# Interleaving one step of an attention kernel singly on the matrix engine

## The chip, the cores and the metric

The kernel runs on one core of one Trainium2 chip. The metric is the device time of one execution in microseconds; the time of the kernel before is the median of three runs. The engines of the core are named as the profile names them: PE is the matrix engine (PEld its weight loads), DVE the vector engine, ACT the scalar engine, POOL the general engine, SP the one that issues DMAs.

## The reference

Four layers work on x (16 batches of 100 rows, 128 wide) with a context of 16 batches of 1444 rows. Layers 1 to 3 begin with a 16-head attention of the normalised x over the context, and that is the part that the change touches:

```python
x = x + _L1_xattn_ref(_layernorm(x), ctx_1024, ctx_1024, ...)   # L2, L3 alike, other weights
q = (query @ Wq.T + bq).reshape(N, Lq, HEADS, HEAD_DIM)
k = (key @ Wk.T + bk).reshape(N, Lk, HEADS, HEAD_DIM)
v = (value @ Wv.T + bv).reshape(N, Lk, HEADS, HEAD_DIM)
score = jax.nn.softmax(jnp.einsum('nqhd,nkhd->nhqk', q, k) * scale, axis=-1)
out = jnp.einsum('nhqk,nkhd->nqhd', score, v).reshape(N, Lq, E)
return out @ Wo.T + bo
```

The feed-forward parts and layer 0 are the same in both kernels.

## The kernel before

`attention_phase` runs once for each of the three layers. It works in 64 **steps**, one for each batch b and each group g of four heads (g = 0 to 3). PE, DVE, ACT and POOL each run their own list of instructions for a step, written out by hand and in order; semaphores hold them together, so an instruction that waits holds up all that is queued behind it on its engine. A loop runs over two batches (eight steps) at a time, and the last two batches are written out behind it. On PE one step s consists of:

- **score pairs** 0 to 5 (`score_pair`, L766): two tiles of 128 context rows (the last has 36) against the 4 x 100 queries. ACT then exponentiates a pair in one instruction (`exponential`, L1062). Two pairs of banks take turns, so pair j waits for the exponential of pair j - 2.
- **maxima** 0 to 11 (`row_max`, `max_chunk`, L741): the scores of a later step in pieces of 484 or 476 columns, for nothing but their maximum. DVE reduces each (`max_reduce`, L931). Two banks take turns, so maximum k waits for the reduction of maximum k - 2 (`max_done`). Maxima 0 to 5 finish the set of step s + 1, maxima 6 to 11 begin that of step s + 2. With maximum 5 come the `heads` (L797), which sum the heads of the step before; DVE normalises them (`normalise`, L945 and L947) after maximum 5 has been written and before it reduces it.
- **attends** (`attend_pairs`, L786): the exponentials times the values, two pairs at a time, three times in a step.
- **extra** work in slots 1, 5 and 9: for g = 1 and 2 a **value block** (`value_use`, L720; two tiles of V of the next batch), for g = 3 and 0 a **K chunk** (`key_chunk`, L705 to L707, a quarter of K of a later batch; g = 3 has chunks 0 and 1 in slots 5 and 9, g = 0 chunks 2 and 3 in slots 1 and 5). For g = 3 slot 1 is the projection of a finished batch (`project`, L813). For a K chunk ACT writes a rounded half (`key_high`, L1020) and then DVE the remainder (`key_low`, L925); for a value block ACT copies it (`values`, L1031). The next chunk waits for the key_low before it, because both use one bank.
- one **shift** (L748): the negated maxima of step s + 1 (`negmax`, L938 on DVE) are transposed, copied by ACT and spread by POOL into the operand of the next step's scores.

The steps with g = 0 and 3 are called K steps below, those with g = 1 and 2 V steps.

The order in a step of PE is, with S for a score pair, M for a maximum, X for an extra, A for an attend and H for the heads: S0 M0 X1 S1 M1 M2 A M3 S2 M4 X5 S3 H M5 M6 A M7 shift S4 M8 X9 S5 M9 M10 A M11. When a batch begins a transpose (`turn`, L804) stands ahead of S5 in g = 0.

On DVE, key_low of slot k follows reduction k. On ACT the exponential of pair j is at place t = 2j + 1, and key_high or values of slot k are at place k + 1, behind the exponential of pair 0, 2 or 4.

Of the kernel before, what the change touches and what calls it, by code (L numbers as in the profile page):

```python
# [552 lines left out]
def attention_phase(nc, m, layer, w, scale):  # L553
# [3 lines left out]
    PAIRS = KT // 2  # L557

    AV_GROUPS = {1: (4, 5), 3: (0, 1), 5: (2, 3)}
# [5 lines left out]
    with ExitStack() as ctx:  # L565
# [45 lines left out]
        block = ctx.enter_context(nc.Block())  # L611

        QUERY_PAIR, SHIFT_PAIR, TURN_PAIR = 0, 4, 5

        K_SLOTS = {NG - 1: {5: 0, 9: 1}, 0: {1: 2, 5: 3}}
        V_SLOTS = {1: {1: 0, 5: 1, 9: 2}, 2: {1: 3, 5: 4, 9: 5}}
# [29 lines left out]
        def is_step(s):  # L648

            return not isinstance(s, int) or s < NG * B  # L650

        def is_batch(b):
            return not isinstance(b, int) or b < B
# [35 lines left out]
        def _(pe):  # L689
# [54 lines left out]
            def shift(s, first=False):  # L744
                pe.wait_ge(negmax_ready, s + 1)
                if not first:
                    pe.wait_ge(shift_sb, s)
                nc.tensor.transpose(p_shift, nm[:], m.ident[0:S, 0:S]).then_inc(negmax_T, 1)  # L748

            def score_pair(par, g, s, b, j, ahead):  # L750
                if j == 0:
                    pe.wait_ge(shift_rows, s + 1)
                pe.wait_ge(probs_ready, PAIRS * (s + 1) + j - 1)
                if j == QUERY_PAIR + 2 and is_step(s + 2):
                    pe.wait_ge(q_sb, s + 3)
                if j == QUERY_PAIR and is_step(s + 2):
                    _, g2, s2, b2 = ahead(2)
                    query(g2, s2, b2)
                if j == SHIFT_PAIR and is_step(s + 1):
                    shift(s + 1)  # L760
                if j == TURN_PAIR and g == 0:
                    turn(par, s)
                for i in range(2):
                    t = 2 * j + i
                    n = tile_rows(t)
                    mm = nc.tensor.matmul(sc[0:n, 2 * (j % 2) + i, 0:GQ], T[0:SROWS, par, g, t * P:t * P + n],  # L766
                                          R[0:SROWS, g, :, :].rearrange("p h s -> p (h s)"), start=True, stop=True)
                mm.then_inc(score_psum, 1)

            def attend_pairs(par, g, s, b, pairs):  # L770
                if pairs[0] == 0:
                    pe.wait_ge(v_done, VU * (b + 1))
                    pe.wait_ge(acc_sb, s + 1)
                pe.wait_ge(probs_ready, PAIRS * (s + 1) + pairs[-1] + 1)
                for j in pairs:
                    mm = pair_products(par, g, j, start=(j == 0), stop=(j == PAIRS - 1))
                mm.then_inc(av_done, len(pairs))
# [23 lines left out]
            def turn(par, s):  # L801

                pe.wait_ge(attn_part, s + 2)
                nc.tensor.transpose(p_attnT, attn[:, 1 - par, :, :, :, :].rearrange("s g p i d -> s (g p i d)"),  # L804
                                    m.ident[0:S, 0:S]).then_inc(attnT_psum, 1)
# [65 lines left out]
            def step(par, g, s, b):  # L871
                def ahead(n):

                    over = (g + n) // NG
                    return (par + over) % 2, (g + n) % NG, s + n, b + over

                def row_max(k):

                    if k < CH // 2 and is_step(s + 1):
                        max_chunk(*ahead(1), k + CH // 2, with_heads=s if k == HEADS_SLOT else None)  # L880
                    elif k >= CH // 2 and is_step(s + 2):
                        max_chunk(*ahead(2), k - CH // 2)
                    elif k == HEADS_SLOT:
                        heads(s)

                def extra(k):

                    if g == NG - 1 and k == OUT_SLOT:
                        project(b)
                    if k in K_SLOTS.get(g, {}):  # L890
                        if g < NG - 1 and is_batch(b + 1):
                            key_chunk(1 - par, b + 1, K_SLOTS[g][k])
                        elif g == NG - 1 and is_batch(b + 2):
                            key_chunk(par, b + 2, K_SLOTS[g][k])
                    if k in V_SLOTS.get(g, {}) and is_batch(b + 1):
                        value_use(1 - par, b + 1, V_SLOTS[g][k])

                for j in range(0, PAIRS, 2):
                    score_pair(par, g, s, b, j, ahead)
                    row_max(2 * j)  # L900
                    for k in range(2 * j, 2 * j + 4):
                        extra(k)
                    score_pair(par, g, s, b, j + 1, ahead)
                    row_max(2 * j + 1)
                    row_max(2 * j + 2)
                    attend_pairs(*(ahead(-1) if j == 0 else (par, g, s, b)), AV_GROUPS[j + 1])
                    row_max(2 * j + 3)

            fori_steps(pe, step)
            attend_pairs(1, NG - 1, NG * B - 1, B - 1, AV_HELD)  # L910
# [6 lines left out]
        def _(dve):  # L917
# [69 lines left out]
            def step(par, g, s, b):  # L987
                for k in range(CH):
                    if k == HEADS_SLOT:
                        if is_step(s + 1):  # L990
                            dve.wait_ge(max_psum, CH * (s + 1) + k + CH // 2 + 1)
                        normalise(par if g else 1 - par, (g - 1) % NG, s)
                    if k < CH // 2 and is_step(s + 1):
                        max_reduce((g + 1) % 2, s + 1, k + CH // 2)
                    elif k >= CH // 2 and is_step(s + 2):
                        max_reduce(g % 2, s + 2, k - CH // 2)
                    if k == CH // 2 - 1 and is_step(s + 1):
                        negmax((g + 1) % 2, s + 1)
                    if k in K_SLOTS.get(g, {}):
                        chunk = K_SLOTS[g][k]  # L1000
                        if g < NG - 1 and is_batch(b + 1):
                            key_low(1 - par, b + 1, chunk)
                        elif g == NG - 1 and is_batch(b + 2):
                            key_low(par, b + 2, chunk)
                    if g == NG - 1 and k == OUT_SLOT + 1:
                        add(b)
# [6 lines left out]
        def _(act):  # L1013
# [14 lines left out]
            def values(par, b, u, bank=kv):  # L1028
                act.wait_ge(v_psum, VU * b + u + 1)
                if u < VU - 1:  # L1030
                    act.activation(vaug[:, par, 2 * u:2 * u + 2, :, 0:2 * HD],  # L1031
                                   bank[:, 0:2 * D].rearrange("p (t h d) -> p t h d", t=2, d=2 * HD), ACT.Copy)\
                       .then_inc(v_done, 1)
                    return

                act.activation(vaug[:, par, KT - 2, :, 0:2 * HD],
                               bank[:, 0:D].rearrange("p (h d) -> p h d", d=2 * HD), ACT.Copy)
                act.activation(vaug[0:TAIL, par, KT - 1, :, 0:2 * HD],
                               bank[0:TAIL, D:2 * D].rearrange("p (h d) -> p h d", d=2 * HD), ACT.Copy)\
                   .then_inc(v_done, 1)  # L1040
# [8 lines left out]
            def shift(s, first=False):  # L1049
                act.wait_ge(negmax_T, s + 1)  # L1050
                if not first:
                    act.wait_ge(shift_rows, s)
                act.activation(ms[KROWS:SROWS, :], p_shift[KROWS:SROWS, :], ACT.Copy).then_inc(shift_sb, 1)  # L1053
# [43 lines left out]
            def step(par, g, s, b):  # L1097
                for t in range(KT):
                    if t % 2:
                        exponential(g, s, b, t // 2)  # L1100
                    if t == 2 and is_step(s + 2):
                        query((g + 2) % NG, s + 2)
                    if t == 4:
                        sums(s)
                    if t - 1 in K_SLOTS.get(g, {}):
                        chunk = K_SLOTS[g][t - 1]
                        if g < NG - 1 and is_batch(b + 1):
                            key_high(1 - par, b + 1, chunk)
                        elif g == NG - 1 and is_batch(b + 2):
                            key_high(par, b + 2, chunk)  # L1110
                    if t - 1 in V_SLOTS.get(g, {}) and is_batch(b + 1):
                        values(1 - par, b + 1, V_SLOTS[g][t - 1])
                    if t in C_SLOTS[g] and is_batch(b + 2):
                        context_high(par, b + 2, C_SLOTS[g][t])

# [1195 lines left out]
```

## Time and profile before

| what | before |
|---|---|
| median of 3 runs | 2807.82 us (2805.99 to 2809.11) |
| the profiled execution | 2806.82 us, its span 2805.0 us |
| PE busy | 2529.1 us (90%) |
| PE weight loads busy | 1775.4 us (63%) |
| DVE busy | 2130.5 us (76%) |
| ACT busy | 1657.8 us (59%) |
| POOL busy | 691.1 us (25%) |

The span runs from the first to the last instruction. The profiled execution is 1.8 us longer than its span and 1.0 us below the median. Matmuls overlap in the records: each is shown for longer than the time until the next can start, so start to start is what a place in the order costs.

### The profile page before, as it was taken

How to read it: one execution, taken by the hardware profiler on the slowest of the kernel's cores; microseconds unless marked ns; L12 is line 12 of the kernel's file. 1: busy time of each engine (PE TensorE's matmuls, PEld its weight loads, DVE VectorE, ACT ScalarE, POOL GpSimd, SP SyncE). 2: the span in 40 equal slices, each digit the busy share in tenths (PEclk: the TensorE clock that was granted, in tenths of full speed). 3: DMA queues.
4: the chain of work that ended last, by engine and by line, in shares of the span. 5: the costliest groups of instructions: out<-in, count | busy, mean ns of one | idle time of the engine just before them, and what ended most of it. 6: DMA issues, size and time to landing. Idle time of an engine off the chain costs nothing. (4 is left out here: it accounts for less than half of the span.)

```text
span 2805.0 us, 63430 instructions
## 1 busy us (share of the span) xinstructions
PE 2529.1 (90%) x19829; PEld 1775.4 (63%) x19829; DVE 2130.5 (76%) x4399; ACT 1657.8 (59%) x3296; POOL 691.1 (25%) x892
## 2 busy tenths in 40 slices
PE   5975899999999956999999999798999999999798
PEld 3652566666666534666666666495666666666698
DVE  4458788788788678787887888677788788788676
ACT  2420566666666523666666666524666666666687
POOL 2000332332332101323323322253232233232000
PEclk9979899999999957999999999798999999999899
DMA  5610332332332202322322322103233233231100
GB/s 154 211 55 0 88 75 61 77 74 59 78 74 48 53 3 46 75 71 67 74 68 69 74 67 71 39 0 78 54 84 74 53 84 74 53 74 33 70 1 13
DMA packets 69679, 180.42 MB, mean 64 GB/s; under 512 B 14233, under 2 KB 41229, under 8 KB 69101
## 3 DMA queue, kind: packets, MB, share of 16 engines
q1 hardware_dynamic: 69584, 179.23, 26.0%
q8 instruction: 51, 0.84, 0.1%
q14 instruction: 44, 0.35, 0.0%
HBM read 71.34 MB, written 0.82 MB: 26 GB/s over the span
## 5 line engine op out<-in xcount | busy, mean ns | idle before, releaser
L931 DVE TENSOR_REDUCE attn_mx<-attn_pmax 100x1 f32<-100x484 f32 x2268 | 1423.9, 655 | 242.9 <-PE attn_pmax L741 215.6
L1062 ACT ACTIVATE attn_pbuf<-attn_sc 128x800 f32<-128x800 f32 x1152 | 961.8, 838 | 333.6 <-PE attn_sc L766 314.9
L741 PE MATMUL attn_pmax<-attn_T,attn_R 96*100 96x484 f32 x2268 | 881.1, 422 | 53.9 <-DVE attn_mx L931 45.9
L766 PE MATMUL attn_sc<-attn_R,attn_T 100*128 100x400 f32 (+1 forms) x2304 | 672.6, 374 | 0.3
L741 PEld LDWEIGHTS attn_pmax<-attn_T,attn_R 96*100 96x100 f32 x2268 | 360.3, 165 | 393.8 <-DVE attn_mx L931 329.5
L786 PE MATMUL attn_acc<-attn_pbuf,all_vaug 128*32 128x200 f32 x9288 | 516.3, 339 | 2.0 <-ACT attn_pbuf L1062 1.4
L786 PEld LDWEIGHTS attn_acc<-attn_pbuf,all_vaug 128*32 128x32 f32 x9288 | 241.5, 109 | 225.5 <-issue 169.2
L766 PEld LDWEIGHTS attn_sc<-attn_R,attn_T 100*128 100x128 f32 (+1 forms) x2304 | 361.9, 185 | 19.9 <-issue 10.7
L1134 POOL TENSOR_TENSOR attn_R<-attn_ms,all_mask 4x400 fp32r<-4x400 f32 x192 | 163.5, 852 | 474.0 <-ACT attn_ms L1053 474.0
L1126 POOL TENSOR_TENSOR attn_hl<-attn_qb,attn_hl 32x100 fp32r<-32x100 f32 x192 | 76.4, 398 | 751.1 <-ACT attn_hl L1047 750.9
L1053 ACT ACTIVATE attn_ms<-attn_sc 4x100 f32<-4x100 f32 x192 | 47.3, 246 | 302.6 <-PE attn_sc L766 295.9
L1140 POOL TENSOR_TENSOR attn_clo<-all_cT,attn_chi 128x362 fp32r<-128x362 f32 (+1 forms) x174 | 166.9, 959 | 199.3 <-ACT attn_chi L1026 199.1
L720 PEld LDWEIGHTS attn_kv<-all_L_WvT,all_cT 128*128 128x128 f32 (+1 forms) x1104 | 164.6, 186 | 16.9
L720 PE MATMUL attn_kv<-all_L_WvT,all_cT 128*128 128x128 f32 (+1 forms) x1104 | 174.5, 277 | 0.0
L1128 POOL TENSOR_TENSOR attn_R<-attn_hl,all_mask 96x400 fp32r<-96x400 f32 x192 | 163.4, 851 | 15.1
L945 DVE RECIPROCAL attn_rden<-attn_pmax 100x4 f32<-100x4 f32 x195 | 35.6, 183 | 156.0 <-PE attn_pmax L741 136.0
L1020 ACT ACTIVATE attn_khi<-attn_kv,all_L_bk 128x362 fp32r<-128x362 f32 (+1 forms) x180 | 100.7, 559 | 54.1 <-PE attn_kv L696 30.6
L925 DVE SCALAR_TENSOR_TENSOR attn_klo<-attn_kv,all_L_bk,attn_khi 128x362 fp32r<-128x362 f32 (+1 forms) x180 | 105.9, 589 | 9.2 <-issue 9.2
L2095 DVE TENSOR_TENSOR ffn_h_lo<-ffn_s,ffn_h_hi 128x400 fp32r<-128x400 f32 x128 | 72.4, 573 | 48.5 <-ACT ffn_h_hi L2006 46.5
L797 PEld LDWEIGHTS attn_pmax<-all_sel,attn_osb 128*100 128x100 f32 x780 | 97.8, 167 | 7.2 <-ACT attn_osb L1068 2.5
L1031 ACT ACTIVATE all_vaug<-attn_kv 128x256 f32<-128x256 f32 x231 | 87.6, 379 | 6.2 <-PE attn_kv L720 6.2
L797 PE MATMUL attn_pmax<-all_sel,attn_osb 128*100 128x18 f32 x780 | 87.8, 227 | 1.4 <-ACT attn_osb L1068 1.4
(342 smaller groups left out, 3142.2 us busy)
## 6 DMA issues: line engine op xcount, KB each, us to landing
attn_T<-attn_khi SPq DMA_DIRECT2D x384, 180.5 KB, 3.8
all_cT<-in_ctxT SPq DMA_DIRECT2D x64, 722.0 KB, 4.2
attn_T<-attn_klo SPq DMA_DIRECT2D x192, 180.5 KB, 3.9
bidaf_cN<-in_ctx SPq DMA_DIRECT2D x16, 704.0 KB
ffn_w<-in_L_fc1T SPq DMA_DIRECT2D x1, 2048.0 KB, 8.1
ffn_w<-in_L_fc2T SPq DMA_DIRECT2D x1, 2048.0 KB, 13.1
ffn_bias<-in_L_bias SPq DMA_DIRECT2D x1, 1024.0 KB
all_X<-in_x SPq DMA_DIRECT2D x1, 800.0 KB
```

The costliest lines, as they stand in the source:

```text
L720: mm = nc.tensor.matmul(bank[0:n, j * D:(j + 1) * D], cT[:, par, t * P:t * P + n], w["WvT"][:], start=True, stop=True)
L741: nc.tensor.matmul(pmax[0:S, k % 2, 0:MC[c]], R[0:KROWS, g, h, :], T[0:KROWS, par, g, at:at + MC[c]], start=True, stop=True).then_inc(max_ ...
L766: mm = nc.tensor.matmul(sc[0:n, 2 * (j % 2) + i, 0:GQ], T[0:SROWS, par, g, t * P:t * P + n], R[0:SROWS, g, :, :].rearrange("p h s -> p (h ...
L786: mm = nc.tensor.matmul(acc[q:q + QUAD, 0:2 * S], vaug[:, par, t, 2 * g + p, :], pbuf[:, place(g, j), i, p * 2 * S:(p + 1) * 2 * S], start ...
L797: mm = nc.tensor.matmul(p_heads[:, 18 * i:18 * (i + 1)], osb[:, i * S:(i + 1) * S], m.sel[:, i, :], start=True, stop=True)
L925: dve.scalar_tensor_tensor(out=klo[:, par, cols], in0=bank[:, 0:key_rows(c)], scalar=w["bk"][:, 0:1], in1=khi[:, par, cols], op0=ALU.add, ...
L931: dve.tensor_reduce(mx[:, sp, h, c:c + 1], pmax[0:S, k % 2, 0:MC[c]], AX.X, ALU.max)\
L1020: act.activation(khi[:, par, key_cols(c)], bank[:, 0:key_rows(c)], ACT.Identity, bias=w["bk"][:, 0:1])\
L1062: act.activation(pbuf[:, place(g, j), :, :], sc[:, 2 * (j % 2):2 * (j % 2) + 2, 0:GQ], ACT.Exp)\
L1128: pool.tensor_tensor(R[0:KROWS, g, :, :], hl[:].unsqueeze(1).to_broadcast([KROWS, HG, S]), m.mask[0:KROWS, :].unsqueeze(2).to_broadcast([K ...
L1134: pool.tensor_tensor(R[KROWS:SROWS, g, :, :], ms[KROWS:SROWS, :].unsqueeze(1).to_broadcast([HG, HG, S]), m.mask[KROWS:SROWS, :].unsqueeze( ...
L1140: pool.tensor_tensor(clo[:, c, 0:key_rows(c)], cT[:, par, key_cols(c)], chi[:, c, 0:key_rows(c)], ALU.subtract)\
```

## The change

PE's order in the first half of a step is written out singly. Against the order above, M1 moves ahead of S1; X5 moves ahead of M4 and S2; and H with M5 moves ahead of S3. It is now: S0 M0 X1 M1 S1 M2 A M3 X5 M4 S2 H M5 S3 M6 A M7 shift S4 M8 X9 S5 M9 M10 A M11. From M6 on it is as before; the shift is issued from the step and not from `score_pair`, behind the same wait. On ACT, key_high and values of slot 1 move ahead of the query copies, those of slot 5 ahead of the exponential of pair 2 (and of the context copy that stands there), those of slot 9 stay. On DVE, key_low of slot 5 moves from behind reduction 5 to behind reduction 4, that of slot 9 from behind reduction 9 to behind reduction 10. Instructions, banks and buffers are the same.

```diff
+        LOW_AT = {1: 1, 5: 4, 9: 10}
+        HIGH_AT = {1: 1, 5: 4, 9: 9}
...
-                if j == SHIFT_PAIR and is_step(s + 1):
-                    shift(s + 1)
...
-                for j in range(0, PAIRS, 2):
-                    score_pair(par, g, s, b, j, ahead)
-                    row_max(2 * j)
-                    for k in range(2 * j, 2 * j + 4):
-                        extra(k)
-                    score_pair(par, g, s, b, j + 1, ahead)
-                    row_max(2 * j + 1)
-                    row_max(2 * j + 2)
-                    attend_pairs(*(ahead(-1) if j == 0 else (par, g, s, b)), AV_GROUPS[j + 1])
-                    row_max(2 * j + 3)
+                score_pair(par, g, s, b, 0, ahead)
+                row_max(0)
+                extra(1)
+                row_max(1)
+                score_pair(par, g, s, b, 1, ahead)
+                row_max(2)
+                attend_pairs(*ahead(-1), AV_GROUPS[1])
+                row_max(3)
+                extra(5)
+                row_max(4)
+                score_pair(par, g, s, b, 2, ahead)
+                row_max(5)
+                score_pair(par, g, s, b, 3, ahead)
+                row_max(6)
+                attend_pairs(par, g, s, b, AV_GROUPS[3])
+                row_max(7)
+                if is_step(s + 1):
+                    pe.wait_ge(probs_ready, PAIRS * (s + 1) + SHIFT_PAIR - 1)
+                    shift(s + 1)
+                score_pair(par, g, s, b, 4, ahead)
...
-                    if k in K_SLOTS.get(g, {}):
-                        chunk = K_SLOTS[g][k]
+                    for slot in [i for i in K_SLOTS.get(g, {}) if LOW_AT[i] == k]:
+                        chunk = K_SLOTS[g][slot]
...
-                    if t - 1 in K_SLOTS.get(g, {}):
-                        chunk = K_SLOTS[g][t - 1]
+                    for slot in [i for i in K_SLOTS.get(g, {}) if HIGH_AT[i] == t]:
+                        chunk = K_SLOTS[g][slot]
...
-                    if t - 1 in V_SLOTS.get(g, {}) and is_batch(b + 1):
-                        values(1 - par, b + 1, V_SLOTS[g][t - 1])
+                    for slot in [i for i in V_SLOTS.get(g, {}) if HIGH_AT[i] == t]:
+                        if is_batch(b + 1):
+                            values(1 - par, b + 1, V_SLOTS[g][slot])
```

PE, the middle of a step with g = 3 (L766 is a score pair, L741 a maximum, L705 to L707 the K chunk of slot 5, L797 the heads), before:

```order
L766 MATMUL attn_sc<-attn_R,attn_T 128x400 x2
L736 REGISTER_ALU
L741 MATMUL attn_pmax<-attn_T,attn_R 100x484
L699 REGISTER_ALU
L705 MATMUL attn_kv<-attn_chi,attn_wk_hi 128x362
L706 MATMUL attn_kv<-attn_chi,attn_wk_lo 128x362
L707 MATMUL attn_kv<-attn_clo,attn_wk_hi 128x362
L753 REGISTER_ALU
L766 MATMUL attn_sc<-attn_R,attn_T 128x400 x2
L736 REGISTER_ALU
L797 MATMUL attn_pmax<-all_sel,attn_osb 100x18 x2
L741 MATMUL attn_pmax<-attn_T,attn_R 100x476
```

The same place of the changed kernel, whose lines are numbered two higher in this part (L743 is a maximum, L707 to L709 the chunk):

```order
L701 REGISTER_ALU
L707 MATMUL attn_kv<-attn_chi,attn_wk_hi 128x362
L708 MATMUL attn_kv<-attn_chi,attn_wk_lo 128x362
L709 MATMUL attn_kv<-attn_clo,attn_wk_hi 128x362
L738 REGISTER_ALU
L743 MATMUL attn_pmax<-attn_T,attn_R 100x484
L755 REGISTER_ALU
L757 REGISTER_ALU
L766 MATMUL attn_sc<-attn_R,attn_T 128x400 x2
L738 REGISTER_ALU
L797 MATMUL attn_pmax<-all_sel,attn_osb 100x18 x2
L743 MATMUL attn_pmax<-attn_T,attn_R 100x476
```

The chunk has moved ahead of M4 and S2, and the heads with M5 follow S2 instead of S3.

DVE, the same step, from reduction 4 to reduction 6 (L931 is a reduction, L945 and L947 the normalising, L938 negmax, L925 key_low of slot 5), before:

```order
L931 TENSOR_REDUCE attn_mx<-attn_pmax 100x1
L991 REGISTER_ALU
L945 RECIPROCAL attn_rden<-attn_pmax 100x4
L947 TENSOR_TENSOR attn_attn<-attn_pmax,attn_rden 100x2x2x8
L931 TENSOR_REDUCE attn_mx<-attn_pmax 100x1
L935 ISA
L938 TENSOR_REDUCE attn_nm<-attn_mx 100x4
L921 REGISTER_ALU
L923 ISA
L925 SCALAR_TENSOR_TENSOR attn_klo<-attn_kv,all_L_bk,attn_khi 128x362
L929 REGISTER_ALU
L931 TENSOR_REDUCE attn_mx<-attn_pmax 100x1
```

The same place of the changed kernel (L948 is a reduction, L962 and L964 the normalising, L955 negmax, L942 key_low):

```order
L948 TENSOR_REDUCE attn_mx<-attn_pmax 100x1
L938 REGISTER_ALU
L940 ISA
L942 SCALAR_TENSOR_TENSOR attn_klo<-attn_kv,all_L_bk,attn_khi 128x362
L1008 REGISTER_ALU
L962 RECIPROCAL attn_rden<-attn_pmax 100x4
L964 TENSOR_TENSOR attn_attn<-attn_pmax,attn_rden 100x2x2x8
L948 TENSOR_REDUCE attn_mx<-attn_pmax 100x1
L952 ISA
L955 TENSOR_REDUCE attn_nm<-attn_mx 100x4
L946 REGISTER_ALU
L948 TENSOR_REDUCE attn_mx<-attn_pmax 100x1
```

key_low has moved from between negmax and reduction 6 to between reduction 4 and the normalising.

## Rows read from the trace of the kernel before

**Rows 1.** The page's costliest groups: instruction, count, busy us, mean ns, idle before.

```profile
L931 DVE TENSOR_REDUCE attn_mx<-attn_pmax 100x1 f32<-100x484 f32 x2268 | 1423.9, 655 | 242.9 <-PE attn_pmax L741 215.6
L1062 ACT ACTIVATE attn_pbuf<-attn_sc 128x800 f32<-128x800 f32 x1152 | 961.8, 838 | 333.6 <-PE attn_sc L766 314.9
```

**Rows 2.** Busy time by stretch: stretch, us, PE, PEld, DVE, ACT, POOL, clock, DMA.

```profile
1300.00:1700.00 400.00, 389.16 (x3393) 264.12 (x3385) 320.32 (x617) 270.04 (x534) 120.83 (x162) 1.00 0.31 71
```

**Rows 3.** Timeline of PE, a step with g = 1: start us, us, instruction.

```profile
1300.98 0.61 PE L766 MATMUL attn_sc<-attn_R,attn_T 100*128 100x400 f32 x2
1301.43 0.39 PE L741 MATMUL attn_pmax<-attn_T,attn_R 96*100 96x484 f32 x1
1301.65 0.61 PE L720 MATMUL attn_kv<-all_L_WvT,all_cT 128*128 128x128 f32 x4
1302.02 0.60 PE L766 MATMUL attn_sc<-attn_R,attn_T 100*128 100x400 f32 x2
...
1302.98 0.89 PE L786 MATMUL attn_acc<-attn_pbuf,all_vaug 128*32 128x200 f32 x16
1303.80 0.47 PE L741 MATMUL attn_pmax<-attn_T,attn_R 96*100 96x484 f32 x1
1304.11 0.54 PE L766 MATMUL attn_sc<-attn_R,attn_T 100*128 100x400 f32 x2
1304.48 0.38 PE L741 MATMUL attn_pmax<-attn_T,attn_R 96*100 96x484 f32 x1
...
1306.40 0.89 PE L786 MATMUL attn_acc<-attn_pbuf,all_vaug 128*32 128x200 f32 x16
1307.31 0.47 PE L741 MATMUL attn_pmax<-attn_T,attn_R 96*100 96x484 f32 x1
...
1308.11 0.46 PE L741 MATMUL attn_pmax<-attn_T,attn_R 96*100 96x476 f32 x1
1308.40 0.61 PE L720 MATMUL attn_kv<-all_L_WvT,all_cT 128*128 128x128 f32 x4
...
1311.00 0.61 PE L766 MATMUL attn_sc<-attn_R,attn_T 100*128 100x400 f32 x2
```

**Rows 4.** Timeline of PE, a step with g = 3; in brackets idle before and releaser.

```profile
1321.30 0.61 PE L766 MATMUL attn_sc<-attn_R,attn_T 100*128 100x400 f32 x2
...
1326.16 0.66 PE L741 MATMUL attn_pmax<-attn_T,attn_R 96*100 96x476 f32 x2
...
1328.00 0.61 PE L766 MATMUL attn_sc<-attn_R,attn_T 100*128 100x400 f32 x2
1329.24 0.46 PE L741 MATMUL attn_pmax<-attn_T,attn_R 96*100 96x476 f32 x1 [0.64 <-DVE attn_mx L931]
1329.55 0.33 PE L705 MATMUL attn_kv<-attn_chi,attn_wk_hi 128*128 128x362 f32 x1
...
1330.05 0.53 PE L766 MATMUL attn_sc<-attn_R,attn_T 100*128 100x400 f32 x2
...
1332.18 0.61 PE L766 MATMUL attn_sc<-attn_R,attn_T 100*128 100x400 f32 x2
```

**Rows 5.** Timeline of DVE, the same step with g = 3.

```profile
1326.64 0.18 DVE L945 RECIPROCAL attn_rden<-attn_pmax 100x4 f32<-100x4 f32 x1 [0.78 <-PE attn_pmax L741]
...
1328.03 0.59 DVE L925 SCALAR_TENSOR_TENSOR attn_klo<-attn_kv,all_L_bk,attn_khi 128x362 fp32r<-128x362 f32 x1 [0.22 <-issue]
```

**Rows 6.** Timeline of PE, a step with g = 0.

```profile
1290.15 0.62 PE L766 MATMUL attn_sc<-attn_R,attn_T 100*128 100x400 f32 x2
...
1297.19 0.61 PE L766 MATMUL attn_sc<-attn_R,attn_T 100*128 100x400 f32 x2
1298.15 0.46 PE L741 MATMUL attn_pmax<-attn_T,attn_R 96*100 96x476 f32 x1 [0.35 <-DVE attn_mx L931]
```

**Rows 7.** Timeline of DVE, the same step with g = 0.

```profile
1295.83 0.18 DVE L945 RECIPROCAL attn_rden<-attn_pmax 100x4 f32<-100x4 f32 x1 [0.76 <-PE attn_pmax L741]
```

**Rows 8.** Timeline of ACT, the step with g = 3 (key_high of slot 5).

```profile
1325.79 0.55 ACT L1020 ACTIVATE attn_khi<-attn_kv,all_L_bk 128x362 fp32r<-128x362 f32 x1
```

More of the change, by code:

```diff
@@ L896, in extra @@
                         value_use(1 - par, b + 1, V_SLOTS[g][k])
-                for j in range(0, PAIRS, 2):
-                    score_pair(par, g, s, b, j, ahead)
-                    row_max(2 * j)
-                    for k in range(2 * j, 2 * j + 4):
-                        extra(k)
-                    score_pair(par, g, s, b, j + 1, ahead)
-                    row_max(2 * j + 1)
-                    row_max(2 * j + 2)
-                    attend_pairs(*(ahead(-1) if j == 0 else (par, g, s, b)), AV_GROUPS[j + 1])
-                    row_max(2 * j + 3)
+                score_pair(par, g, s, b, 0, ahead)
[18 more added lines that the diff above has]
+                score_pair(par, g, s, b, 4, ahead)
+                row_max(8)
+                extra(9)
+                score_pair(par, g, s, b, 5, ahead)
+                row_max(9)
+                row_max(10)
+                attend_pairs(par, g, s, b, AV_GROUPS[5])
+                row_max(11)
             fori_steps(pe, step)
```

## The prediction, made before the run

> **What bounds the kernel now.** I read the busy shares by stretch first. In 400 us of an attention layer PE is busy 389.16 us, DVE 320.32, ACT 270.04, at the full granted clock [rows 2]. So PE looks like the bound with 2.7% to spare, and DVE, at 80%, should never hold anything up. But a matmul's record is longer than the time until the next one starts: the score pair at 1301.43 - 1300.98 = 0.45 us costs 0.45 and is recorded with 0.61 [rows 3]. So I went on to the timeline of PE and took the distance from start to start as the price of each place, in a V step and in both K steps.
>
> The V step (g = 1) lasts 10.02 us, from the score pair at 1300.98 to that at 1311.00 [rows 3]. Nearly all of it is PE streaming: a score pair 0.37 (1304.11 to 1304.48) or 0.45 when the instruction ahead is of another kind; a value block 0.37; an attend 0.82; a maximum 0.22 to 0.30. Two small stretches are waits: the second attend takes 0.91 until M7 (1306.40 to 1307.31) where another takes 0.82 (1302.98 to 1303.80), and M8 takes 0.29 until the value block (1308.11 to 1308.40) where M0 takes 0.22. Together that is 0.16 us, and it is all a reorder can gain in a V step.
>
> The K steps are longer: 10.88 us for g = 3 (1321.30 to 1332.18) [rows 4] and 10.83 us for g = 0 (1290.15 to 1300.98) [rows 3, 6]. Yet they stream less: a chunk takes 0.50 (1329.55 to 1330.05) [rows 4] where a block takes 0.37, but they hold two chunks against three blocks. So some 1 us of a K step is waiting. The largest wait is in front of M8: with g = 3 it starts 1.24 us after score pair 4 (1328.00 to 1329.24), against 0.45 for a pair that is followed at once, and the bracket names DVE's reduction [rows 4]. With g = 0 it is 0.96 (1297.19 to 1298.15) [rows 6].
>
> What is DVE doing ahead of that? It sits idle for 0.78 us until M5 arrives, since the heads and M5 are put into PE behind the chunk and a score pair. Then it has everything at once: the normalising, reduction 5, negmax, another 0.22 us in which it only steps through its waits, key_low for 0.59, and then reduction 6, for which M8 waits [rows 5]. With g = 0 the idle time is 0.76 [rows 7]. So DVE is not short of time; its work comes in the wrong order, and PE pays for that in the K steps.
>
> **What each edit costs.** No instruction is added or removed apart from one wait for an exponential that the score pair behind it waits for anyway. Only starts move. I count from the start of the step's score pair 0.
>
> *PE's stream.* The changes between kinds of matmul, which cost the extra 0.08 of a score pair or maximum, are as many before as after. Before, M0 to the first attend is M, block, pair, M, M: 0.22 + 0.37 + 0.45 + 0.22 + 0.30. After it is M, block, M, pair, M: 0.22 + 0.37 + 0.30 + 0.37 + 0.30. Both are 1.56. A block followed at once by a maximum doesn't occur before. Its cost lies between 0.37 + 0.22 and 0.37 + 0.30; I take the dearer, by the maximum that follows an attend (1303.80 to 1304.11) [rows 3]. So PE's own work stays, and only waits can go.
>
> *How much could go at all.* From start to start, waiting is about 1 us in a K step and 0.16 in a V step [rows 3, 4, 6], some 2.3 us in the four steps of a batch. The Trainium skill, "Trainium Kernel Development and Optimization", section Performance Expectations, calls matmul busy time a bad measure of headroom and points to the weight-load share instead. By that share, 264.12 of 400 [rows 2], a third would be free, an estimate of some 14 us in four steps. The trace agrees that 97% busy hides waits, but not that a third is free; I take the 2.3 us.
>
> *V steps.* M5 is issued ahead of score pair 3 and so 0.37 earlier; reductions 5 and 6 follow, and M7 and M8 find them done. Gain 0.15 of the 0.16.
>
> *K step, g = 3.* The order drawn by these prices: first attend 1.93, M3 2.75, the chunk at 3.13 (0.1 of that is a wait for the addition of the projection that shares its bank, which is now nearer), M4 3.63, S2 3.85, heads 4.22, M5 4.51. Before, M5 started at 1326.16 - 1321.30 = 4.86 and the reciprocal 0.48 later at 5.34 [rows 4, 5]. After, DVE has key_low first. Reduction 4 can start at 4.07 and takes 0.66 [rows 1], the 0.22 of waits and 0.59 of key_low follow: 5.47, and the reciprocal is at 5.48, or 0.14 later than before although M5 came earlier. From the reciprocal to M8 it was 1329.24 - 1326.64 = 2.60; key_low and its 0.22 are gone from there: 1.79. M8 is at 7.27 against 7.94 before. All that follows M8 is as before. **Gain 0.67.**
>
> *K step, g = 0.* Drawn alike, M4 is at 3.74, its reduction ends at 4.84 and key_low, without the 0.22 (only the first chunk of a batch has it), at about 5.34. The reciprocal is at 5.37 against 1295.83 - 1290.15 = 5.68 [rows 6, 7]. From there to M8 it was 2.32, of which key_low accounted for 0.55 net of overlap: 7.14 against 8.00. **Gain 0.86.** Behind M8 a smaller wait, M10 for reduction 8, remains.
>
> *ACT.* In slot 5 key_high goes ahead of exponential 2. Before it started at 1325.79, or 4.49 [rows 8]; drawn after, the chunk ends at 3.8 and key_high runs 3.83 to 4.39, so key_low at 4.88 finds it done with 0.49 to spare (0.2 with g = 0). Exponential 2 then starts later than before, at about 4.75 with its 0.84 [rows 1] ending by 5.6; what needs it is the shift behind M7, at about 6.8. So 1.2 us hide it. The query copies, moved behind key_high or values of slot 1, are needed by score pair 2, more than 1 us later. POOL and SP only follow; a chunk that is split earlier lets its DMAs go earlier.
>
> *Sum.* Of the 16 batches of a layer 15 have chunks with g = 0, 14 with g = 3, and 15 have value blocks in two steps: 15 x 0.86 + 14 x 0.67 + 30 x 0.15 = 26.8 us, and three layers give 80 us. From the profiled execution's 2806.8 that is **2727 us**; it lies 1.0 below the median, which I neglect.
>
> **Rivals.** *All waits go.* A K step can't well be shorter than a V step without waits, 9.86. Then the gains are 0.97, 1.02 and 0.16: (14.6 + 14.3 + 4.8) x 3 = 101, **2706 us**. Against it: M10 and M7 are drawn within 0.1 us of DVE's reductions.
>
> *Half.* key_low now stands in front of reduction 5, and M7 waits for that. If M7 loses what M8 gains, the K steps give half: (6.5 + 4.7 + 4.5) x 3 = 47, **2760 us**. For it: the reciprocal with g = 3 is drawn later than before.
>
> *Nothing changes.* If PE could pass a waiting maximum and go on with what is queued behind it, the chunk behind M8 would fill the wait already, a new order would free nothing, and the time would stay at **2807 us**. The trace speaks against it: PE idles 0.64 us in front of M8 and the chunk starts only 0.31 after M8 [rows 4], though key_low, which frees the chunk's bank, was over at 1328.62 [rows 5]. The Trainium skill has a rule of this kind ("TensorE: Matmul & The Clock Gate", Part 3, The mechanism): PE draws weight loads ahead of matmuls in flight, from a window 64 deep. This trace shows none drawn past a load that waits for a semaphore.
>
> *Slower.* If key_high comes late, everything behind key_low does: the normalising, reduction 5, M7, the shift. Before, the normalising didn't depend on the chunk. 1.5 us late costs 1.3 in g = 0 and 1.0 in g = 3 after the slack: -0.44 x 15 - 0.33 x 14 + 4.5 = -6.7, times three -20: **2827 us**. It decides from about 1.3 us on. Against it: ACT is busy only 270 of 400 us [rows 2].
>
> **How the numbers follow.** Chances: forecast 0.62, all waits 0.13, half 0.15, nothing 0.05, slower 0.05. About 0.2% (5.6 us) is what a measurement can tell from no change. Faster takes the first three, 0.90; same 0.05; slower 0.05. The range takes in all waits gone, the forecast and half, with margin for the unpriced block-to-maximum place (0.08 more at two places in some 180 steps is 29 us): 2685 to 2780.
>
> **What would show it.** Right: M8 follows score pair 4 by about 0.45 to 0.55 in both K steps; the K steps last 10.0 and 10.2 us and the V steps 9.85; key_low stands ahead of the reciprocal, and DVE's idle time ahead of the reciprocal is gone in K steps. Wrong: DVE waits for ACT at key_low; M7 or M10 idles longer than 0.3 us; a maximum behind a block costs over 0.30; PE waits for an exponential in front of score pair 4.

## The result and the profile after

| | before | after |
|---|---|---|
| median of 4 runs | 2807.22 us (2805.99 to 2809.11) | 2710.21 us (2709.66 to 2711.07) |
| span of the profiled execution | 2805.0 us | 2707.8 us |

The ratio is 0.9654, with a 95% interval of 0.9637 to 0.9671: 97 us faster, where 80 were forecast. The time lies within the range, on the fast side of the forecast of 2727 us and nearer to the rival in which all waits go (2706).

The same stretch of 400 us of a layer, busy time by engine (PE, PEld, DVE, ACT, POOL, clock, DMA), against [rows 2]:

```profile
1250.00:1650.00 400.00, 399.09 (x3564) 282.23 (x3566) 342.29 (x653) 287.11 (x564) 127.34 (x170) 1.00 0.31 72
```

PE went from 389.16 to 399.09, 2.5% of the stretch. The four steps of a batch went from 41.98 to 39.71 us (the sums of the first two rows of the table of experiments below), which is 5.4%. PE's records overlap, so its busy time hid half of what there was to gain.

PE in a step with g = 3 (start us, us, instruction), which answers to [rows 4]: the score pair 0 at the start; M3, the first two matmuls of the chunk of slot 5, M4, M5; then the second attend, M7, score pair 4, M8, the first matmul of the next chunk; and the next step's score pair 0. S2 and the heads, between M4 and M5, are among the rows left out:

```profile
1278.69 0.61 PE L766 MATMUL attn_sc<-attn_R,attn_T 100*128 100x400 f32 x2
...
1281.49 0.46 PE L743 MATMUL attn_pmax<-attn_T,attn_R 96*100 96x484 f32 x1
1281.79 0.39 PE L707 MATMUL attn_kv<-attn_chi,attn_wk_hi 128*128 128x362 f32 x1
1282.02 0.33 PE L708 MATMUL attn_kv<-attn_chi,attn_wk_lo 128*128 128x362 f32 x1
...
1282.35 0.38 PE L743 MATMUL attn_pmax<-attn_T,attn_R 96*100 96x484 f32 x1
...
1283.23 0.44 PE L743 MATMUL attn_pmax<-attn_T,attn_R 96*100 96x476 f32 x1
...
1284.19 0.89 PE L786 MATMUL attn_acc<-attn_pbuf,all_vaug 128*32 128x200 f32 x16
1285.01 0.47 PE L743 MATMUL attn_pmax<-attn_T,attn_R 96*100 96x484 f32 x1
...
1285.34 0.61 PE L766 MATMUL attn_sc<-attn_R,attn_T 100*128 100x400 f32 x2
1285.79 0.38 PE L743 MATMUL attn_pmax<-attn_T,attn_R 96*100 96x476 f32 x1
1286.01 0.33 PE L707 MATMUL attn_kv<-attn_chi,attn_wk_hi 128*128 128x362 f32 x1
...
1288.65 0.61 PE L766 MATMUL attn_sc<-attn_R,attn_T 100*128 100x400 f32 x2
```

The step lasts 9.96 us (1278.69 to 1288.65) against 10.88. M8 follows score pair 4 by 0.45 us, where it was 1.24, and the bracket with DVE's reduction is gone. The chunk follows M8 by 0.22, where it was 0.31.

DVE in the same step, which answers to [rows 5]: reductions 3 and 4, key_low of slot 5, reciprocal, its multiplication, reduction 5, negmax, reductions 6 to 8:

```profile
1281.99 1.45 DVE L948 TENSOR_REDUCE attn_mx<-attn_pmax 100x1 f32<-100x484 f32 x2 [0.36 <-PE attn_pmax L743]
1283.35 0.58 DVE L942 SCALAR_TENSOR_TENSOR attn_klo<-attn_kv,all_L_bk,attn_khi 128x362 fp32r<-128x362 f32 x1
1283.86 0.17 DVE L962 RECIPROCAL attn_rden<-attn_pmax 100x4 f32<-100x4 f32 x1
1284.07 0.19 DVE L964 TENSOR_TENSOR attn_attn<-attn_pmax,attn_rden 100x32 f32<-100x32 f32 x1
1284.17 0.64 DVE L948 TENSOR_REDUCE attn_mx<-attn_pmax 100x1 f32<-100x476 f32 x1
1284.85 0.17 DVE L955 TENSOR_REDUCE attn_nm<-attn_mx 100x4 f32<-100x12 f32 x1
1284.95 1.92 DVE L948 TENSOR_REDUCE attn_mx<-attn_pmax 100x1 f32<-100x484 f32 x3
```

Ahead of the reciprocal DVE was idle for 0.78 us; now it isn't idle, since key_low fills that place. And key_low itself, which stood behind negmax with 0.22 us of idle time before it, starts behind reduction 4 without any. ACT had written the rounded half by then, 0.24 us earlier (1283.11); ACT, key_high of slot 5:

```profile
1282.55 0.56 ACT L1037 ACTIVATE attn_khi<-attn_kv,all_L_bk 128x362 fp32r<-128x362 f32 x1 [0.59 <-PE attn_kv L709]
```

PE at the end of a step with g = 0, which answers to [rows 6]: score pair 4, M8, the transpose, score pair 5, M9 and M10, the last attend, and the next step's score pair 0 (M11 and the query are left out):

```profile
1255.58 0.61 PE L766 MATMUL attn_sc<-attn_R,attn_T 100*128 100x400 f32 x2
1256.03 0.39 PE L743 MATMUL attn_pmax<-attn_T,attn_R 96*100 96x476 f32 x1
1256.25 0.25 PE L804 MATMUL attn_sc<-all_ident,attn_attn 100*128 100x100 f32 x1
1256.28 0.62 PE L766 MATMUL attn_sc<-attn_R,attn_T 100*128 100x400 f32 x2
1256.73 0.89 PE L743 MATMUL attn_pmax<-attn_T,attn_R 96*100 96x484 f32 x2
1257.55 0.89 PE L786 MATMUL attn_acc<-attn_pbuf,all_vaug 128*32 128x200 f32 x16
...
1258.78 0.61 PE L766 MATMUL attn_sc<-attn_R,attn_T 100*128 100x400 f32 x2
```

M8 follows score pair 4 by 0.45 here too (0.96 before). What stays is M10: the two maxima take 0.82 until the attend (1256.73 to 1257.55) where a V step's pair takes 0.53 (1266.83 to 1267.36, the same instructions of the V step behind it), so 0.29 us of waiting is left with g = 0. The V step behind it, with g = 1, is now 9.81 us (1258.78 to 1268.59) against 10.02. A step with g = 2 stays some 0.31 us longer than one with g = 1, as before: its last value block, which holds the tile of 36 rows, takes 0.65 us until score pair 5 (1275.80 to 1276.45; 0.66 before, 1318.39 to 1319.05) where the others take 0.37. The profile names nothing that PE waits for there, and no run changes it.

### The profile page after: what moved, and what is told of

The parts are those of the page before. It is cut to its first block and busy times, and to the rows that moved or that the text cites. A ratio compares the mean times of both kernels' runs of the same rounds, so it can differ in the third digit from the quotient of the medians.

```text
span 2707.8 us, 63430 instructions
## 1 busy us (share of the span) xinstructions
PE 2478.5 (92%) x19829; PEld 1787.8 (66%) x19829; DVE 2144.5 (79%) x4399; ACT 1667.3 (62%) x3296; POOL 693.1 (26%) x892
## 5 line engine op out<-in xcount | busy, mean ns | idle before, releaser
L948 DVE TENSOR_REDUCE attn_mx<-attn_pmax 100x1 f32<-100x484 f32 x2268 | 1450.0, 657 | 248.2 <-PE attn_pmax L743 204.6
L743 PE MATMUL attn_pmax<-attn_T,attn_R 96*100 96x484 f32 x2268 | 930.8, 422 | 5.4 <-DVE attn_mx L948 3.0
L766 PE MATMUL attn_sc<-attn_R,attn_T 100*128 100x400 f32 (+1 forms) x2304 | 655.2, 366 | 0.3
L743 PEld LDWEIGHTS attn_pmax<-attn_T,attn_R 96*100 96x100 f32 x2268 | 374.2, 166 | 261.2 <-DVE attn_mx L948 203.6
L766 PEld LDWEIGHTS attn_sc<-attn_R,attn_T 100*128 100x128 f32 (+1 forms) x2304 | 382.4, 185 | 43.9 <-issue 10.7
L942 DVE SCALAR_TENSOR_TENSOR attn_klo<-attn_kv,all_L_bk,attn_khi 128x362 fp32r<-128x362 f32 (+1 forms) x180 | 105.2, 584 | 0.0
L797 PEld LDWEIGHTS attn_pmax<-all_sel,attn_osb 128*100 128x100 f32 x780 | 93.3, 167 | 15.8 <-DVE attn_mx L948 6.0
L797 PE MATMUL attn_pmax<-all_sel,attn_osb 128*100 128x18 f32 x780 | 88.5, 228 | 3.4 <-DVE attn_mx L948 2.0
L1043 ACT ACTIVATE attn_chi<-all_cT 128x362 fp32r<-128x362 f32 (+1 forms) x174 | 85.9, 495 | 0.0
```

The costliest lines, as they stand in the source:

```text
L743: nc.tensor.matmul(pmax[0:S, k % 2, 0:MC[c]], R[0:KROWS, g, h, :], T[0:KROWS, par, g, at:at + MC[c]], start=True, stop=True).then_inc(max_ ...
L797: mm = nc.tensor.matmul(p_heads[:, 18 * i:18 * (i + 1)], osb[:, i * S:(i + 1) * S], m.sel[:, i, :], start=True, stop=True)
L942: dve.scalar_tensor_tensor(out=klo[:, par, cols], in0=bank[:, 0:key_rows(c)], scalar=w["bk"][:, 0:1], in1=khi[:, par, cols], op0=ALU.add, ...
L948: dve.tensor_reduce(mx[:, sp, h, c:c + 1], pmax[0:S, k % 2, 0:MC[c]], AX.X, ALU.max)\
```

## The experiments

The experiments ran in three groups, each beside the kernel before, whose median there was 2805.9, 2807.2 and 2805.2 us. The ratio is to the kernel before of the same group, so kernels of different groups are compared by it. Times of steps are medians over the three layers from the traces, without the steps at the loop's jump.

| kernel | median us | ratio, interval | g = 0 | g = 1 | g = 2 | g = 3 |
|---|---|---|---|---|---|---|
| before | 2807.2 | 1 | 10.84 | 9.99 | 10.30 | 10.85 |
| after | 2710.2 | 0.9654 (0.9637 to 0.9671) | 9.86 | 9.80 | 10.12 | 9.93 |
| PE alone | 2757.7 | 0.9826 (0.9810 to 0.9843) | 10.33 | 9.80 | 10.11 | 10.54 |
| ACT and DVE alone | 2762.3 | 0.9847 (0.9831 to 0.9864) | 10.46 | 9.99 | 10.31 | 10.22 |
| after, ACT as before | 2818.9 | 1.0050 (1.0033 to 1.0067) | 11.16 | 9.80 | 10.12 | 11.08 |
| after, DVE as before | 2750.4 | 0.9797 (0.9781 to 0.9813) | 10.21 | 9.81 | 10.12 | 10.54 |
| after, M1 back | 2723.0 | 0.9700 (0.9683 to 0.9716) | 10.02 | 9.80 | 10.12 | 10.10 |
| after, slot 5 back | 2739.5 | 0.9756 (0.9740 to 0.9773) | 10.20 | 9.81 | 10.12 | 10.22 |
| after, M9 ahead | 2700.2 | 0.9619 (0.9603 to 0.9635) | 9.87 | 9.80 | 10.09 | 9.94 |
| the same, M10 late with g = 0 | 2698.3 | 0.9612 (0.9596 to 0.9628) | 9.57 | 10.01 | 10.09 | 9.93 |

**PE's order alone.** From the changed kernel:

```diff
-        LOW_AT = {1: 1, 5: 4, 9: 10}
-        HIGH_AT = {1: 1, 5: 4, 9: 9}
+        LOW_AT = {1: 1, 5: 5, 9: 9}
+        HIGH_AT = {1: 2, 5: 6, 9: 10}
```

> PE's new order alone; ACT and DVE keep the chunk's two halves at their old places (key_high of slot 5 behind exponential 2, key_low of slot 5 behind reduction 5 and negmax). Theory (the gain is made where DVE's work stands ahead of M8): M5 comes 0.35 us earlier with g = 3 and 0.5 with g = 0, but key_low still stands between negmax and reduction 6, so M8 gains only that; V steps gain their full 0.18. (15 x 0.5 + 14 x 0.35 + 30 x 0.18) x 3 = 53 us, about 2755 us, M8 still waiting 0.4 us in K steps, and key_low showing its 0.22 us of idle time with g = 3 again. Rival (single spacing on PE is all of it): about 2710 us, no wait at M8.

Measured: 2757.7 us. V steps have their whole gain, so that comes from PE's order alone. In the step with g = 3 key_low is back behind negmax, and its idle time is back too; in PE M8 waits 0.36 us for the reduction behind it. First DVE, then M8 in PE:

```profile
1305.59 0.17 DVE L955 TENSOR_REDUCE attn_nm<-attn_mx 100x4 f32<-100x12 f32 x1
1305.97 0.59 DVE L942 SCALAR_TENSOR_TENSOR attn_klo<-attn_kv,all_L_bk,attn_khi 128x362 fp32r<-128x362 f32 x1 [0.21 <-issue]
```

```profile
1307.19 0.46 PE L743 MATMUL attn_pmax<-attn_T,attn_R 96*100 96x476 f32 x1 [0.36 <-DVE attn_mx L948]
1307.49 0.33 PE L707 MATMUL attn_kv<-attn_chi,attn_wk_hi 128*128 128x362 f32 x1
```

PE's order alone is half of the gain, and leaves over half of the largest wait (0.36 of 0.64 us).

**ACT's and DVE's moves alone.** The kernel before (its order on PE, its shift), with the changed kernel's slots on ACT and DVE (the loops that read the two tables are as in the change and left out here):

```diff
+        LOW_AT = {1: 1, 5: 4, 9: 10}
+        HIGH_AT = {1: 1, 5: 4, 9: 9}
```

> PE's old order; only the chunk's halves on ACT and DVE stand at their new places. Theory: key_low goes into DVE's idle time ahead of the reciprocal, but the chunk is on PE as late as before, so key_high ends at 4.95 (g = 3) and 5.3 (g = 0) and the reciprocal slips by 0.25; M8 is earlier by 0.55 and 0.3. (15 x 0.3 + 14 x 0.55) x 3 = 37 us, about 2770 us; V steps keep 10.0 us. Rival (spacing is all of it): no change, about 2807 us.

Measured: 2762.3 us. V steps don't change. K steps gain 0.38 and 0.63; since the chunk is still late on PE, DVE now waits for ACT at key_low, as these rows of DVE show (key_low, reciprocal):

```profile
1305.69 0.59 DVE L927 SCALAR_TENSOR_TENSOR attn_klo<-attn_kv,all_L_bk,attn_khi 128x362 fp32r<-128x362 f32 x1 [0.44 <-ACT attn_khi L1022]
1306.20 0.17 DVE L947 RECIPROCAL attn_rden<-attn_pmax 100x4 f32<-100x4 f32 x1
```

The two halves, 48 and 44 us, add up to 92 of the 97; the other 5 need both.

**The changed kernel with ACT as before.**

```diff
-        HIGH_AT = {1: 1, 5: 4, 9: 9}
+        HIGH_AT = {1: 2, 5: 6, 9: 10}
```

> The changed kernel, but ACT writes the halves at the old places: key_high of slot 5 behind exponential 2 again. Theory of the slower rival (whatever delays key_high delays key_low, the normalising, reduction 5 and M7): key_low of slot 5 comes 1.1 us later, M7 waits about 1.0 us in each K step, 29 x 3 x 1.0 = 87 us given back, about 2797 us, and V steps stay at 9.8 us. Rival (DVE has enough slack there): about 2710 us.

Measured: 2818.9 us, slower than before. key_high follows exponential 2 again, DVE waits 1.11 us for it, and with DVE's place ahead of the normalising that goes on to M7. ACT (exponential 2, key_high), then DVE (key_low, reciprocal), then PE (the attend and M7):

```profile
1333.28 0.84 ACT L1079 ACTIVATE attn_pbuf<-attn_sc 128x800 f32<-128x800 f32 x1 [0.86 <-PE attn_sc L766]
1334.01 0.56 ACT L1037 ACTIVATE attn_khi<-attn_kv,all_L_bk 128x362 fp32r<-128x362 f32 x1
```

```profile
1334.61 0.59 DVE L942 SCALAR_TENSOR_TENSOR attn_klo<-attn_kv,all_L_bk,attn_khi 128x362 fp32r<-128x362 f32 x1 [1.11 <-ACT attn_khi L1037]
1335.12 0.17 DVE L962 RECIPROCAL attn_rden<-attn_pmax 100x4 f32<-100x4 f32 x1
```

```profile
1334.25 0.89 PE L786 MATMUL attn_acc<-attn_pbuf,all_vaug 128*32 128x200 f32 x16
1336.13 0.46 PE L743 MATMUL attn_pmax<-attn_T,attn_R 96*100 96x484 f32 x1 [0.99 <-DVE attn_mx L948]
```

M7 starts 1.88 us after the attend, where 0.82 is the attend's own. The K steps lose 1.30 and 1.15 us against the changed kernel, more than the 1.0 expected. With g = 0 slot 1 lost its earlier key_high too, and M4 is 0.15 later (3.83 us after score pair 0 instead of 3.68, medians); and in both K steps the instruction behind M8 follows it by 0.30 instead of 0.22. So the mechanism of the slower rival exists, and one line of the diff decides between 3.5% faster and 0.5% slower.

**The changed kernel with DVE as before.**

```diff
-        LOW_AT = {1: 1, 5: 4, 9: 10}
+        LOW_AT = {1: 1, 5: 5, 9: 9}
```

> The changed kernel with DVE's key_low at its old places (behind reduction 5 and negmax), PE and ACT as changed. Theory (the place of key_low on DVE is the whole difference between PE alone and the full change; key_high's earlier place only lets key_low take it): as with PE alone, about 2757 us. Rival (the earlier key_high shares in it): clearly under 2750 us.

Measured: 2750.4 us, between the two. With g = 3 the step is as with PE alone (10.54): ACT's earlier key_high gives nothing there while key_low stays at its old place. M8 is 0.52 later than in the changed kernel and all behind it 0.60, so slot 9's move on DVE, which is taken back here too, shows no gain of its own. With g = 0 the step is 0.12 shorter than with PE alone: that is ACT's move of slot 1. The idle time ahead of key_low, summed over the kernel, is 18.2 us with PE alone and 9.1 us here; the half that went is the wait for key_high in slot 1 with g = 0, 0.20 us in each such step.

**M1 back behind score pair 1.**

```diff
                 extra(1)
-                row_max(1)
                 score_pair(par, g, s, b, 1, ahead)
+                row_max(1)
                 row_max(2)
```

> The changed kernel with M1 back behind score pair 1, the rest as changed. Theory (what counts is which of DVE's work stands ahead of the reductions that M7 and M8 wait for; single spacing as such is worth nothing): V steps and g = 3 stay, with g = 0 reduction 1 and the key_low behind it come 0.35 later and M4 waits 0.16: 7 us, about 2717 us. Rival (single spacing is the gain, so a third of the new order is lost): about 2740 us.

Measured: 2723.0 us, 6 us more than expected. V steps stay at 9.80 and 10.12, so M1's single spacing in itself gives nothing there. g = 0 loses 0.16, as expected. That g = 3 loses 0.17 too was not expected: with reduction 2 later, the addition of the projection behind it is later, and the chunk in slot 5, which waits for it, follows M3 by 0.44 us instead of 0.30 (M3, first matmul of the chunk):

```profile
1287.28 0.47 PE L743 MATMUL attn_pmax<-attn_T,attn_R 96*100 96x484 f32 x1
1287.72 0.40 PE L707 MATMUL attn_kv<-attn_chi,attn_wk_hi 128*128 128x362 f32 x1
```

**Slot 5 back behind S2 and M4.**

```diff
-                extra(5)
-                row_max(4)
                 score_pair(par, g, s, b, 2, ahead)
+                row_max(4)
+                extra(5)
                 row_max(5)
```

> The changed kernel with slot 5 back behind score pair 2 and M4 (S2 M4 X5 H M5 S3), ACT and DVE as changed. Theory (a chain from the chunk over key_high, key_low, the normalising and reduction 5 to M7 with only some 0.15 us of slack): the chunk is 0.6 later, key_low 0.33 to 0.43, M7 waits 0.2 (g = 3) to 0.3 (g = 0): 21 us, about 2731 us, V steps stay at 9.8. Rival (the chunk's place on PE doesn't matter once M5 is early): about 2710 us.

Measured: 2739.5 us, 8 us more than expected. DVE waits 0.44 us for key_high at key_low with g = 3, and PE is idle for 0.19 in front of M7 (first DVE, then PE):

```profile
1298.08 0.60 DVE L942 SCALAR_TENSOR_TENSOR attn_klo<-attn_kv,all_L_bk,attn_khi 128x362 fp32r<-128x362 f32 x1 [0.44 <-ACT attn_khi L1037]
```

```profile
1299.61 0.47 PE L743 MATMUL attn_pmax<-attn_T,attn_R 96*100 96x484 f32 x1 [0.19 <-DVE attn_mx L948]
```

The K steps lose 0.34 and 0.29. The chain was expected rightly, its slack over-estimated. V steps don't lose anything by it.

**The second half spaced singly too.**

```diff
                 extra(9)
+                row_max(9)
                 score_pair(par, g, s, b, 5, ahead)
-                row_max(9)
                 row_max(10)
```

> The changed kernel with the second half of the step spaced singly too: M9 goes ahead of score pair 5. Theory (PE streams without a break but for the 0.29 us that M10 waits with g = 0): M10's wait goes, but M9 comes too early for reduction 7 with g = 0 and waits about 0.2 instead; PE's stream is the same, so 2706 to 2711 us. Rival (single spacing gains wherever it is used): 0.1 to 0.2 us in every step, 2680 to 2695 us.

Measured: 2700.2 us, 10 us less, where the theory gave 0 to 4 and the rival 15 to 30. The table shows that no step got shorter but g = 2 by 0.03. What got shorter is the one step of eight that ends with the loop's jump: 10.30 us in the changed kernel, 9.94 here. Two more kernels were made for that, from the changed kernel, with M9 ahead of score pair 5 only where `edge` holds: in the first at `par == 1 and g == NG - 1`, in the second everywhere else (the line that sets it is left out).

```diff
+                if edge:
+                    row_max(9)
                 score_pair(par, g, s, b, 5, ahead)
-                row_max(9)
+                if not edge:
+                    row_max(9)
```

> The changed kernel with M9 ahead of score pair 5 in one step of eight alone, the last ahead of the loop's jump back. Theory (the 10 us of the second half spaced singly come from the jump, whose 0.37 us with 18 jumps go): 6.5 us, about 2703 us, the step at the jump as long as the other steps with g = 3, 9.94. Rival (they come from the spacing of the other steps): about 2709 us, that step still at 10.3.

Measured: 2703.8 us (ratio 0.9634, 0.9621 to 0.9647), the step at the jump 9.96.

> The changed kernel with M9 ahead of score pair 5 in all steps but the last ahead of the loop's jump back. Theory of the jump: the step there stays at 10.3, only the 0.03 of the steps with g = 2 remain, 1 us, about 2709 us. Rival (spacing): about 2702 us.

Measured: 2708.1 us (0.9650, 0.9637 to 0.9663), that step 10.30. By their medians these two hardly part from the changed kernel, but they part from each other, and the step times say where: the gain sits at the jump, then, and not in the spacing. The 18 jumps at 0.36 us make 6.5 of the 10 us, the 0.03 of the steps with g = 2 another 1.4; the rest is within the intervals. PE at the jump, M11 and the query behind it, in the changed kernel and in the one with M9 ahead everywhere:

```profile
1327.97 0.46 PE L743 MATMUL attn_pmax<-attn_T,attn_R 96*100 96x476 f32 x1
1328.55 0.41 PE L729 MATMUL attn_sc<-all_xnT,all_L_WqT 128*96 x2
```

```profile
1324.36 0.46 PE L743 MATMUL attn_pmax<-attn_T,attn_R 96*100 96x476 f32 x1
1324.66 0.34 PE L729 MATMUL attn_sc<-all_xnT,all_L_WqT 128*96 x2
```

The query follows M11 by 0.58 us in the one and by 0.30, as everywhere else, in the other.

**M10 behind the attend with g = 0.** From the kernel with M9 ahead; other steps as there.

```diff
-                row_max(9)
+                if g:
+                    row_max(9)
                 score_pair(par, g, s, b, 5, ahead)
-                row_max(10)
+                row_max(10 if g else 9)
                 attend_pairs(par, g, s, b, AV_GROUPS[5])
+                if not g:
+                    row_max(10)
```

> The kernel with M9 ahead of score pair 5, except with g = 0, where M9 stays behind it and M10 goes behind the last attend. Theory: M10's wait of 0.29 us with g = 0 is the last large one; the attend hides it, but reduction 10 then comes late for the next step's M0 (0.15) and the maximum behind the attend costs 0.08 more, so 0.06 us a step remain: 2 to 3 us under that kernel's 2700 us, no difference that can be measured. Rival (nothing is late next): 13 us, about 2687 us.

Measured: 2698.3 us, not to be told from 2700.2. The last large wait for DVE can be moved but not removed this way: g = 0 is 0.30 shorter and g = 1, whose first maxima find reduction 10 late, 0.21 longer. Its median is the lowest of all versions run, but the intervals don't tell it from the one with M9 ahead.

## Why the prediction was right, and where its sizes were off

**PE's stream is unchanged:** right within 0.03 us. A V step's order costs 9.80 us, its old 9.99 less the two small waits of 0.16 would be 9.83. A maximum behind a value block takes 0.30 until the next, the dearer of the two bounds, as taken.

**V steps gain 0.15:** measured 0.19 and 0.18, a little over the 0.16 that was taken for all that could go there. PE alone gives the whole of it.

**The K step with g = 3 gains 0.67:** the step that was mis-sized. It gained 0.92. The drawn order held up to there: M4 was drawn at 3.63 us after score pair 0 and stands at 3.66, M5 at 4.51 and stands at 4.54. But the 0.22 us that DVE spent ahead of key_low was carried along to the new place. It isn't a fixed price of this key_low: it appears where that follows negmax (0.22 before, 0.21 with PE alone and with DVE as before) and not where it follows a reduction. Besides, DVE's work was added up by its recorded times, 0.66 and 0.59, though DVE's records overlap as PE's do: key_low, recorded with 0.58, costs 0.51 until the reciprocal (1283.35 to 1283.86). The terms as written, 4.07, 0.66, 0.22 and 0.59, even make 5.54, and the prediction's 5.47 doesn't say where 0.07 went. The reciprocal, drawn at 5.48, is at 5.17, and so DVE no longer decides when M8 comes: it is at 7.10, where PE's own stream puts it, and not at 7.27. The second error is the sentence that all behind M8 is as before: M8, which waited, was followed after 0.31, and now that it doesn't wait, after 0.22. Here that is another 0.09 us, with g = 0 another 0.08. The drawn 0.67, 0.17 for M8's place and 0.09 behind it make 0.93, against 0.92 measured.

**The K step with g = 0 gains 0.86:** measured 0.98. M8 was drawn at 7.14 and is at 7.13 (1256.03 less the score pair 0 at 1248.90), but that agreement is luck. The drawing has M8 wait for DVE, with the reciprocal at 5.37; the reciprocal is at 5.18, and M8 waits for nothing: it follows score pair 4 by 0.45, where PE's own stream puts it. DVE, the reciprocal:

```profile
1254.08 0.17 DVE L962 RECIPROCAL attn_rden<-attn_pmax 100x4 f32<-100x4 f32 x1
```

Of the 0.12 that wasn't forecast, 0.08 is again the place behind M8. M10's wait, which the prediction left standing, is still there with 0.29.

**The sum.** With the measured gains, (15 x 0.98 + 14 x 0.92 + 15 x 0.19 + 15 x 0.18) x 3 = 99 us, against 97.2 between the spans. No other place in the kernel is needed to explain it. The four steps of a batch lost 2.27 us, nearly the 2.3 that the prediction took for all their waiting, and yet M10's 0.29 is left: that bound was a little low.

**key_high in time, slack 0.49 and 0.2:** key_high ends at 4.42, drawn at 4.39, and key_low starts behind reduction 4 without a wait. But it starts at 4.66 and not at 4.88, so the slack with g = 3 was 0.24, since the 0.22 in it didn't exist: with slot 5 back behind S2, DVE waited 0.44 there. The break-even was put at 1.3 us of lateness; with ACT as before key_high ended 1.40 later than in the changed kernel (5.82 after score pair 0), and that was 0.5% slower than before.

**The rivals.** "All waits go" gave 2706 and came closer than the forecast, though not in its reasoning: M10's wait is still there, and its floor, a V step's length, isn't one. A K step streams less: with M10 late, the step with g = 0 lasts 9.57 us, a V step with all waits gone 9.80. "Half" assumed that M7 would lose what M8 gains; M7 follows its attend by 0.82, without any wait (1284.19 to 1285.01 with g = 3). "Nothing changes" is out by the result. The rule of the Trainium skill named beside it ("TensorE: Matmul & The Clock Gate", Part 3, The mechanism), that PE draws weight loads ahead of matmuls in flight, isn't seen here to reach past a load that waits for a semaphore: with PE alone M8 idles 0.36 us, and the chunk behind it, whose bank is free since key_low ended at 1306.56, starts 0.30 after M8.

## What to carry to other kernels

An engine at 80% busy can hold up one that looks 97% busy, if the work that others wait for stands behind work that nobody waits for: look for its idle time just ahead of a burst, and put the uncritical piece there. A piece moved ahead of critical work makes its own producer critical, so the producer has to move with it: here the whole gain needed all three engines' lists to change together, and leaving out ACT's turned 3.5% faster into 0.5% slower. Price places in an engine's order from start to start, on DVE as on PE, and a wait by more than its idle time: behind the M8 that waited the next instruction started 0.09 us later too.

## What the runs showed of the hardware that was not expected

The loop's jump costs PE time: the step that ends with it takes 0.36 us more than its like in the kernels before and after (11.21 against 10.85, 10.30 against 9.93), 18 times in three layers. The same step of the loop's last pass, which no jump back follows, doesn't show it (10.86 and 9.94). One maximum issued ahead of the last score pair takes it away (9.94 and 9.96). What of the jump it hides, and why that order lets it, the runs don't settle.

DVE's idle time of 0.21 to 0.22 us ahead of key_low of slot 5 with g = 3 depends on what stands before it: it is there behind a short negmax of 0.17 us and not behind a reduction of 0.65 us. With g = 0 key_low of slot 5 followed negmax before the change too, and shows none. The kernel lets only the one with g = 3, that of a batch's first chunk, wait for four more semaphores, those of the DMAs that spread K. That the engine steps through its waits while the instruction ahead still runs, and that only a long one hides them all, would explain both; it was not tried by itself.
